# One-hots of the one-head attention: eight single comparisons in place of two of repeated operands

## The edit

Each one-hot is made by one `tensor_scalar` over 128 x 128 elements, with the step's column of `dloc` as the scalar of each partition. Before, one `tensor_tensor` over 128 x 512 elements made four, with both operands read through broadcast views (the row repeated four times, each column of `dloc` repeated 128 times). The semaphore is still raised once for four one-hots, by the last of them.

```diff
                     if reused:
                         dve.wait_ge(*ph.at("mm", step - RING * GROUP + GROUP))
-                    for k in (0, 4):
-                        nc.vector.tensor_tensor(onehot_b[b][:, k:k + 4, :], iota_row[:, :].unsqueeze(1).broadcast_to([P, 4, P]),
-                                                dloc[:, bass.ds(step + k, 4)].unsqueeze(2).broadcast_to([P, 4, P]),
-                                                ALU.is_equal).then_inc(ph("onehot"), 1)
+                    for k in range(GROUP):
+                        made = nc.vector.tensor_scalar(onehot_b[b][:, k, :], iota_row[:, :], dloc[:, bass.ds(step + k, 1)], None,
+                                                       ALU.is_equal)
+                        if k % 4 == 3:
+                            made.then_inc(ph("onehot"), 1)
```

## The computation

```python
def _gat_conv(x, W, a_src, a_dst, b, src, dst, n):      # src, dst with self loops
    xw = x @ W
    e = jax.nn.leaky_relu((xw @ a_src)[src] + (xw @ a_dst)[dst], 0.2)
    m = jax.ops.segment_max(e, dst, num_segments=n)
    ex = jnp.exp(e - m[dst])
    s = jax.ops.segment_sum(ex, dst, num_segments=n)
    alpha = ex / (s[dst] + 1e-16)
    agg = jax.ops.segment_sum(alpha[:, None] * xw[src], dst, num_segments=n)
    return agg + b
```

## Where the time went without the edit

| | |
|---|---|
| time, median of 3 runs | 3510.5 us (3508.52 to 3514.1) |
| profiled execution: time, span | 3511.7 us, 3509.9 us |
| busy in the span | PE 2575.1, DVE 2363.3, POOL 2170.6, ACT 1251.8 us |
| stretch 860 to 1290 us (430 us) | PE 293.37, DVE 291.35, POOL 330.06, ACT 136.18 us busy |
| the same stretch | TensorE's granted clock 0.76, DMA 126 GB/s |

### Profiler output for the unedited kernel

How to read it: one execution, slowest core, us unless ns; L and a number is a source line. 1 busy time by engine, 2 the same in 40 slices (tenths; PEclk the granted TensorE clock), 3 DMA queues, 4 the chain that set the end, 5 groups by cost and what they waited for, 6 DMA issues and landing times. The chain is left out here.

```text
span 3509.9 us, 58726 instructions
## 1 busy us (share of the span) xinstructions
PE 2575.1 (73%) x11066; PEld 1797.0 (51%) x11067; DVE 2363.3 (67%) x6714; ACT 1251.8 (36%) x2780; POOL 2170.6 (62%) x2205
## 2 busy tenths in 40 slices
PE   4779999955766663788888788888889636666661
PEld 3456666633444441466665555666666424444440
DVE  8766666535666667566667335777774438888888
ACT  2122222223333333666666233333333533333331
POOL 0077777727777773577777305777772367777772
PEclk9789999986777776899999899999999867777775
DMA  3155555534444450788888403333332044444441
GB/s 88 44 153 173 172 172 169 161 92 121 126 125 125 127 122 12 229 266 264 261 260 257 88 21 93 104 104 102 102 103 39 22 119 127 127 126 127 127 84 37
DMA packets 235551, 453.74 MB, mean 129 GB/s; under 512 B 49949, under 2 KB 149685, under 8 KB 235446
## 3 DMA queue, kind: packets, MB, share of 16 engines
q0 software_dynamic: 99840, 274.68, 29.7%
q1 hardware_dynamic: 135606, 178.02, 15.1%
HBM read 380.24 MB, written 72.28 MB: 129 GB/s over the span
## 5 line engine op out<-in xcount | busy, mean ns | idle before, releaser
L1533 DVE TENSOR_TENSOR acc<-acc,psum 128x256 f32 (+2 forms) x2080 | 876.1, 421 | 399.6 <-PE psum L1064 243.8
L1064 PE MATMUL psum<-G,onehot 128*128 128x256 f32 x2496 | 781.8, 409 | 158.2 <-DVE acc L1533 139.7
L1064 PEld LDWEIGHTS psum<-G,onehot 128*128 128x128 f32 x2496 | 429.2, 192 | 398.6 <-DVE acc L1533 281.9
L654 POOL DMA_INDIRECT G<-table_gcn,srcI x416 | 394.7, 949 | 304.2 <-DVEq L1489 174.6
L654 POOL DMA_INDIRECT G<-table_msg,srcI x416 | 396.0, 952 | 207.9 <-issue 90.5
L654 POOL DMA_INDIRECT G<-table_gate,srcI x416 | 405.8, 975 | 159.8 <-issue 84.5
L1218 PE MATMUL psum<-G,onehot 128*128 128x258 f32 (+1 forms) x576 | 224.6, 543 | 4.2 <-DVE G L1723 1.5
L1096 PE MATMUL psum<-w_gate,HT 128*128 128x256 f32 x832 | 218.8, 386 | 0.0
L1879 DVE SCALAR_TENSOR_TENSOR G<-H,G 128x256 f32<-128x256 f32 x416 | 175.5, 422 | 55.7 <-DMA G<-table_gate,srcI 35.5
L654 POOL DMA_INDIRECT G<-table_heads,srcI x144 | 148.6, 1032 | 92.4 <-DMA table_heads<-H 48.8
L1314 PE MATMUL psum<-Q,H 128*128 x832 | 200.6, 385 | 3.2 <-DVE G L1942 3.2
(11 more groups left out here) (292 smaller groups left out, 4992.9 us busy)
## 6 DMA issues: line engine op xcount, KB each, us to landing
H<-gate_rows SPq DMA_DIRECT2D x416, 128.0 KB
gate_rows<-HT SPq DMA_DIRECT2D x52, 512.0 KB
HT<-dloc_rows SPq DMA_DIRECT2D x52, 512.0 KB, 4.3
gate_rows<-Q SPq DMA_DIRECT2D x46, 512.0 KB
HT<-in_edge_attr SPq DMA_DIRECT2D x52, 128.0 KB
G<-table_gcn,srcI POOLq DMA_INDIRECT x416
G<-table_gate,srcI POOLq DMA_INDIRECT x416
G<-table_msg,srcI POOLq DMA_INDIRECT x416
```

The lines of the kernel that those rows point to most:

```text
L654: pool.indirect_dma_start(out=places[b][:, k, 0:width], out_offset=None, in_=table, in_offset=bass.IndirectOffsetOnAxis(ap=srcI[:, step:st ...
L1064: nc.tensor.matmul(banks[4 + k % 2][:, 0:D], onehot[:, k, :], G[:, k, 0:D], start=True, stop=True).then_inc(ph("mm"), 1)
L1533: nc.vector.tensor_tensor(acc[:, bass.ds(reg, 1), 0:width], acc[:, bass.ds(reg, 1), 0:width], banks[sums_in[k % len(sums_in)]][:, 0:width] ...
```

## Timing with the edit

About level: a run takes 0.31% less time than it did.

The changed kernel takes 3497.9 us (median of 7 runs, 3495.0 to 3500.6), the kernel before beside it 3510.1 us (7 runs, 3504.8 to 3514.1). The ratio is 0.9969, with a 95% interval of 0.9959 to 0.9979: 12.2 us less. The profiled execution took 3495.0 us, its span is 3493.2 us.

A forecast was written before the change was run, and what follows sets the result against it. GpSimd's back-to-back gathers were taken to set the one-head attention's pace. 26 rounds x (0.46 - 0.05) gave 10.7 us off, taken as 9 to 10, with DVE's added time free: 3501 us, range 3493 to 3512.

The forecast's parts named there:

- gathers no longer held by wide comparisons: One-head attention: removing the long hold beside gathers takes 26 x (0.46 - 0.05) = 10.7 us off, taken as 9 to 10.
- DVE's longer work hidden: One-head attention: single comparisons add 0.9 us of DVE a round, 23 us over 26 rounds, which cost nothing.
- what wide comparisons cost the gathers: In the one round looked at, two pairs of wide comparisons lengthened gathers by about 0.46 us in all.
- 0.05 us a round for the single ones: Single comparisons leave gathers almost undisturbed, as in the first layer, where gathers stay at 949 ns.
- DVE's 3.6 us of idle time: DVE's idle time a round before the rescale, until TensorE lets it go on; the added 0.9 us falls into it.
- The rival, delays in proportion to DVE's time: Single comparisons delay gathers by 1.74/1.29 of 0.46, 0.62 us a round; with some of DVE's 0.9 us showing, 3516 us.

## Looking back

### Why the prediction was right, and where one reading was off

**What was forecast and what came.** 3501 us was forecast, 9 to 10 us less, with the way there: gathers no longer held by wide comparisons, DVE's longer work hidden. The kernel took 3497.9 us, 12.2 us less, ratio 0.9969 (0.9959 to 0.9979).

**The main cause of the gain is shown.** GpSimd issues the 416 gathers of the one-head attention one after the other with 0.30 us between them and never waits, so what is taken off a gather is taken off the attention. The wide comparison read two tensors from SBUF, and a gather that began under it made no headway until it had ended: the gather ended 0.82 us after the comparison, for up to 0.5 us more in the rounds, and 2.2 us more in the attention's first row of four, which held it to the row's end. That a hold in the rounds goes with the one comparison under way, and not with the row, shows with single comparisons of two tensors: 16 of 22 held gathers ended 0.82 us after a comparison that had others of its row still behind it. Over the attention that made 13.4 us of gather time, after the change 1.9. The proof is the kernel before with the row of 0 to 127 read from PSUM: the same number of equally long comparisons (684 ns each), only one of their inputs in SBUF, and the time falls by 11.5 us (3512.3 to 3500.8), the gather time lost beside the comparisons to 0.4 us. DVE's pace, its order of work and the number of its instructions are ruled out as the source of the gain by it. (That kernel also puts TensorE's products of the targets into one bank; the gathers' own durations, not only the time, show what was gained.)

The change alters two things at once, the form of a comparison and its length. With the length alone changed (single comparisons of two tensors) the gather time fell from 13.4 to 6.2 us; with the form alone (wide comparisons, one tensor in PSUM) to 0.4. Shorter instructions make the holds shorter, one tensor in PSUM ends them. A long fp32 comparison of one tensor and a scalar was not run, so how much of the change's gain is due to its form isn't shown.

The gathers' excess and the time agree: it fell by 10.4 us with the change (time 12.2 us less), by 4.4 us with short comparisons of two tensors (4.1 us less), by 11.8 us with the row in PSUM (11.5 us less). Within the attention, up to the next layer's first gather, the profiled executions give 9.6, 2.9 and 10.9 us less, each about 1 us short of the gathers' gain (1.5 with the short ones). As it is so with the row in PSUM too, where DVE has no more to do than before, that loss is not the price of DVE's longer work.

The Trainium skill, SBUF — State Buffer, "Who interferes with whom", says that a DVE instruction with two SBUF inputs contends with a GpSimd instruction that reads SBUF. The traces agree, if it is the gather's indices (`srcI`, in SBUF) that GpSimd reads: 3.14 us beside four wide comparisons of two SBUF tensors, 0.95 us with one of them in PSUM. The same section tells of a probe in which `tensor_tensor` did not stall DMA, and infers that making descriptors only needs the write side; these gathers were held by it, and the measurement decides. It also counts `tensor_scalar` among the operations that can take the shared ports in a two-port mode, where their operands meet its conditions. The traces have both: the fp32 single comparisons left 38 of 58 gathers at 0.94 to 0.96 us and the others at up to 1.06; the comparison of 128x2048 bf16 elements held gathers for up to 1.94 us.

**The size of the gain.** The prediction took 0.46 us a round as what wide comparisons cost the gathers, from one round, 12 us over 26 rounds, and 0.05 us a round for the single ones. Measured over all rounds: 13.4/26 = 0.52 us and 1.9/26 = 0.07 us. Both slightly more; the difference, 11.5 us, against 10.7 summed in the prediction, which then rounded down to 9 to 10 for the denser rows. 3.14 - 0.95 = 2.2 us of the 13.4 is one gather at the start of the attention, outside the window that the rows came from.

**DVE's 3.6 us of idle time was not all free: this reading was wrong.** The prediction let 0.9 us a round of longer DVE work vanish in 3.6 us of idle time before the rescale. It did vanish, but with much less room than was read from the profile. Part of that time is fixed. When TensorE's product is early, 0.9 us still pass between DVE's last add and the rescale, and at each return of the loop of three rounds DVE stands still for about 4 us: in the changed kernel and in those with added sums the profile puts many of these stops (3.9 to 4.7 us) down to no wait, where TensorE's product was there already. That makes, as an estimate, (4.0 + 0.9 + 0.9)/3 = 1.9 us a round, so 1.6 us were free before, and 0.6 are left after the change. With one more sum behind every eight one-hots, 0.68 us long, the attention lasted 11.8 us longer than with the same sum over 4 elements, 0.16 us long: of the 27 us between them, 0.6 us a round found idle time, the rest did not. The profile of the kernel before put all 3.6 us down to TensorE; that names what came last, not how long DVE would have been idle without it. By this estimate the 0.9 us still fitted into the 1.6 us, and a change twice as dear for DVE would not have.

**The rival, delays in proportion to DVE's time.** It would have given 3516 us. Single comparisons keep DVE busy longer than wide ones (0.8 us more in a row of 16: 3.25 against 2.48) and cost the gathers 1.9 us in place of 13.4, so DVE's busy time isn't what counts. In one place it is true of comparisons of two tensors: 16 short ones in a row, 3.29 us, made a gather last 3.95 us.

**What the change leaves.** The comparison over 128x2048 bf16 elements still holds gathers: 15.0 us before, 16.3 after. It was not touched in any run.

### What to carry to other kernels

Where GpSimd issues indirect gathers back to back, read their maximum beside their median, and look for what DVE runs under the long ones: a comparison of two SBUF tensors can hold up another engine. Give it a scalar column, or put one input into PSUM; here either took off 0.3%. Shorter instructions alone took off 0.1%, as most holds ended with the instruction under way. Before calling an engine's idle time free, look for the same wait where its releaser was early: what remains there is not free. An instruction added in one loop can slow another one.

### What the runs showed that I had not expected

- A held gather resumes at one of two points. Beside one-hot comparisons every held gather ended 0.82 us after the end of one of them. Beside the bf16 comparison it was 1.29 to 1.30 us long when that ended 0.47 to 0.48 us into it, and 1.94 to 1.95 when it ended 1.12 us into it, which is 0.82 us again. But when the bf16 comparison began 0.45 us or more after the gather, the gather ended only 0.12 us after it (the changed kernel's timeline below: 919.28 and 919.40 us). An unheld gather takes 0.946 us, so it seems to have two places where it can be stopped, 0.12 and 0.82 us after its start. What it does there isn't shown.

```profile
917.96 1.44 POOL L654 DMA_INDIRECT HT<-table_gat,srcI  x1 [0.30 <-issue]
918.56 0.72 DVE L1649 TENSOR_SCALAR HT<-HT,iota_col 128x2048 bf16<-128x2048 bf16 x1
```

- A few instructions more in the DVE program brought a stop of 3.5 to 3.8 us at each return of a loop far behind them (0.3 us in the kernel before and after), and 115 packets of instructions in place of 84 or 85; the kernel became some 21 us slower than the changed one although the added sums took 0.16 us each. The Trainium skill, Runtime: NRT & Kernel Launch, "Instruction fetch mechanics", says that a taken branch to a place outside the two blocks of instructions that are loaded forces them to be fetched first. The larger number of packets agrees. DVE runs more instructions in the changed kernel too (7026 in place of 6714), and it stayed free of the stop in that loop.
- TensorE's granted clock in the stretch of 860 to 1290 us was 0.76 before, 0.69 after and 0.78 with the row in PSUM, with 293, 320 and 290 us of busy time. The gathers set the pace in all three, and the two fast kernels lie on either side of the one before, so the clock doesn't explain the gain; what lowered it after the change isn't shown.
